# Slot 1 and last step in another order, step 0's first scores ahead of the maxima, batch 1's Q rows read in halves

**Profiler page.** One profiled execution on the slowest core, in us unless ns is written; L12 is line 12 of the kernel. 1 busy time (PEld: TensorE's weight loads), 2 busy tenths in 40 slices (PEclk: granted clock), 3 DMA queues, 4 the chain that ended last, 5 costly groups with the idle time before them and its releaser, 6 DMA issues.

```text
span 167.7 us, 4268 instructions
## 1 busy us (share of the span) xinstructions
PE 153.7 (92%) x1598; PEld 97.3 (58%) x1598; DVE 131.3 (78%) x313; ACT 113.6 (68%) x248; POOL 62.7 (37%) x114
## 2 busy tenths in 40 slices
PE   5977996999989899999999999999999979999693
PEld 5765663454546456555655555555566537656592
DVE  5787996797698969997997899799979923825762
ACT  3362466498998999877778777777777666584130
POOL 8748984533672695060025005200700160100100
PEclk9999999699999999999999999999999999999999
DMA  4668968776479628925500830291000001000021
GB/s 156 206 187 236 212 129 265 203 119 186 146 152 243 179 47 157 307 67 115 81 6 0 162 66 0 37 158 33 4 2 5 32 2 64 4 0 0 0 68 31
DMA packets 17797, 17.06 MB, mean 102 GB/s; under 512 B 1584, under 2 KB 16176, under 8 KB 17104
## 3 DMA queue, kind: packets, MB, share of 16 engines
q1 hardware_dynamic: 17422, 16.50, 41.3%
q10 hardware_dynamic: 354, 0.28, 0.5%
HBM read 9.24 MB, written 7.34 MB: 99 GB/s over the span
## 4 chain that ended last, share of the span: by engine, by line
PE 64%; DVE 11%; ACT 9%; issue 7%; POOL 5%; DMA 2%; ACTq 0%; POOLq 0%
PE score_bank L322 13%; PE pv_bank L398 12%; PE ffn_bank L457 4%; PE prep_bank L472 4%; PE max_bank L342 4%; DVE neg_max L967 4%; PE ffn_bank L460 4%; ACT probs L716 3%; PE post_bank L443 2%; DMA q_ops<-max_t 2%; PE post_bank L419 2%; PE ffn_bank L356 2%; PE ffn_bank L360 2%; PE post_bank L369 1%; ACT xn L749 1%
## 5 line engine op out<-in xcount | busy, mean ns | idle before, releaser
L967 DVE TENSOR_REDUCE neg_max<-max_bank 128x2 f32<-128x512 f32 x123 | 79.1, 685 | 13.6 <-PE max_bank L342 13.4
L716 ACT ACTIVATE probs<-score_bank 128x512 f32<-128x512 f32 x128 | 69.6, 599 | 11.8 <-PE score_bank L322 11.6
L322 PE MATMUL score_bank<-q_ops,k_ops 51*128 51x256 bf16 x256 | 41.6, 274 | 3.4 <-DMA q_ops<-max_t 1.8
L342 PE MATMUL max_bank<-k_ops,q_ops 49*128 49x256 bf16 x246 | 41.4, 275 | 0.3
L322 PEld LDWEIGHTS score_bank<-q_ops,k_ops 51*128 51x128 bf16 x256 | 18.9, 94 | 24.4 <-ACT probs L716 12.4
L398 PE MATMUL pv_bank<-probs,v_ops 128*32 128x256 f32 x480 | 32.9, 392 | 0.0
L1284 POOL TENSOR_TENSOR rstd<-var,minus_half 128x2 f32<-128x2 f32 x8 | 5.7, 707 | 55.5 <-DVE var L1064 55.5
L398 PEld LDWEIGHTS pv_bank<-probs,v_ops 128*32 128x32 f32 x480 | 12.8, 110 | 11.6 <-issue 6.7
L342 PEld LDWEIGHTS max_bank<-k_ops,q_ops 49*128 49x128 bf16 x246 | 16.0, 94 | 4.9 <-DVE neg_max L967 2.9
L806 ACT ACTIVATE tanh<-ffn_bank 128x256 f32<-128x256 f32 x17 | 6.5, 383 | 8.0 <-PE ffn_bank L460 8.0
L457 PE MATMUL ffn_bank<-xn_t,wff 128*128 128x256 f32 x36 | 11.4, 398 | 0.0
(11 more groups left out here) (157 smaller groups left out, 242.9 us busy)
## 6 DMA issues: line engine op xcount, KB each, us to landing
k_ops<-k_rows SPq DMA_DIRECT2D x7, 384.0 KB, 4.5
q_ops<-q_rows SPq DMA_DIRECT2D x7, 384.0 KB, 6.1
k_rows<-kq_parts SPq DMA_DIRECT2D x8, 192.0 KB, 3.0
q_rows<-kq_parts SPq DMA_DIRECT2D x8, 192.0 KB, 2.9
k_rows<-kq_parts SPq DMA_DIRECT2D x8, 128.0 KB, 2.6
q_rows<-kq_parts SPq DMA_DIRECT2D x8, 128.0 KB, 2.5
out<-x_all SPq DMA_DIRECT2D x7, 128.0 KB, 2.0
wff_int<-w_ff SPq DMA_DIRECT2D x1, 576.0 KB, 4.3
```

What stands on the lines that cost most here:

```text
L322: mm = pe.matmul(score_bank[k % 2][:, t * S:(t + 1) * S], rows(k_ops, b, ROWS)[:, k, t * P:(t + 1) * P], rows(q_ops, b, ROWS)[:, k, :], st ...
L342: mm = pe.matmul(bank_of_max(b, k)[:, t * S:(t + 1) * S], rows(q_ops, b, MAX_ROWS)[:, k, t * P:(t + 1) * P], rows(k_ops, b, MAX_ROWS)[:, k ...
L716: act.activation(probs[:, k % RING].rearrange("p t s -> p (t s)"), score_bank[k % 2][:, :], ACT.Exp, scale=SCALE).then_inc(probs_ready, 1)
L967: dve.tensor_reduce(neg_max[:, b % 2, :, k], bank_of_max(b, k)[:, :].rearrange("p (t s) -> p t s", t=TT), AX.X, ALU.max, negate=True).then ...
```

**Timings so far.**

| | before |
|---|---|
| time, median of 3 runs (lowest to highest) | 170.38 us (169.38 to 174.33) |
| time of the profiled execution | 169.66 us |
| its span | 167.7 us |
| TensorE busy (matmuls) | 153.7 us, 92% |
| VectorE busy | 131.3 us, 78% |
| ScalarE busy | 113.6 us, 68% |
| GpSimd busy | 62.7 us, 37% |
| chain that ended last | TensorE 64%, VectorE 11%, ScalarE 9%, issue 7%, GpSimd 5%, DMA 2% |

**Reference program.**

```python
x = x + xattn(layernorm(x), ctx, mask)
x = x + ffn(layernorm(x))
# xattn, for each head
scores = einsum('bhtd,bhsd->bhts', Q, K) / sqrt(8)     # masked with -inf
out = softmax(scores, axis=-1) @ V                     # then @ w_o.T
# ffn, hidden width 384, integer weights times 1/127
h = silu(x @ wg.T) * (x @ wu.T);  y = h @ wd.T
```

**Modification.** In slot 1 (the first batch's maxima and what runs beside them) the copy of the first eight maxima to `max_t` moves ahead of the copies of batch 3's K and Q; the shift is sent by SyncE, between two halves of batch 1's Q rows; the fill of `q_ops[1]` becomes two halves at earlier places. In step 0 the scores of heads 0 and 1 are made before the joint loop of scores and maxima, which is then two heads ahead in the scores; more `keep_warm` matmuls are put in. In steps 3 to 6 the down projection goes to other banks and is copied in halves. In the last step four banks take the scores (`bank_of_last`), the down projection of batch b-3 and b-2 moves behind the last attention projection, and the rings of `tanh`, `gated` and `hidden` have three places instead of two.

```diff
 V_RING = 6
 OUTPUTS_ON_POOL = 4
 PARTS_RING = 4
+GATED_RING = 3
+HIDDEN_RING = 3
 WEIGHT_SCALE = 1.0 / 127.0
 EPS = 1e-5
 ONES_PAIR = 1.0 + 0x3F80 / 2.0**23
         recip = sb("recip", [P, 4 * LANES, 2], F32)
         attn = sb("attn", [P, TT, 2, LANES, 2, DK], F32)
         attn_t = sb("attn_t", [P, S], F32)
-        tanh = sb("tanh", [P, 2, S], F32)
-        gated = sb("gated", [P, 2, S], F32)
-        hidden = sb("hidden", [P, 2, CH, S], F32)
+        tanh = sb("tanh", [P, GATED_RING, S], F32)
+        gated = sb("gated", [P, GATED_RING, S], F32)
+        hidden = sb("hidden", [P, HIDDEN_RING, CH, S], F32)
         x_in = [sem(f"x_in{i}") for i in range(4)]
...
                                                                           "part3_done"))
         k1_part3, q1_part3 = sem("k1_part3"), sem("q1_part3")
         max_part1, max_part2 = sem("max_part1"), sem("max_part2")
-        parts_cleared, down_copied, y_added = sem("parts_cleared"), sem("down_copied"), sem("y_added")
+        parts_cleared, down_half_done, down_half_copied = (sem(n) for n in ("parts_cleared", "down_half_done",
+                                                                            "down_half_copied"))
+        down_copied, y_added = sem("down_copied"), sem("y_added")
         block = ctx.enter_context(nc.Block())
         def bank_of_max(b, k):
-            return (max_bank[0], max_bank[1], score_bank[0])[k % 3] if b == 0 else max_bank[k % 2]
+            return (max_bank[0], max_bank[1], score_bank[1])[k % 3] if b == 0 else max_bank[k % 2]
+
+        def bank_of_last(k):
+            return (score_bank[0], score_bank[1], max_bank[0], max_bank[1])[k % 4]
         def rows(ops, b, n):
             first = HALF_ROWS * (b % 2)
...
             lo, hi = FIRST_READS[g]
             eng.dma_start(rows(ops, 0, SPREAD)[:, lo:hi].rearrange("r h s -> r (h s)"),
                           dram[0].ap()[:, S * lo:S * hi]).then_inc(landed[g], 16)
+
+        def half_from_dram(eng, g):
+            lo, hi = HALF * g, HALF * (g + 1)
+            eng.dma_start(rows(q_ops, 1, SPREAD)[:, lo:hi].rearrange("r h s -> r (h s)"),
+                          q_rows[1].ap()[:, S * lo:S * hi]).then_inc(q_half[g], 16)
         def spread_shift(eng, b, g):
             first = HALF_ROWS * (b % 2) + SHIFT_ROW
             from_dram(sp, 1, 1)
             sp.wait_ge(mask_ready, 1)
             spread_mask(sp, 1)
-            from_dram(sp, 1, 0)
-            sp.wait_ge(max_t_ready, 1)
+            sp.wait_ge(q_bounced[1], 16 * PARTS)
+            half_from_dram(sp, 0)
+            spread_shift(sp, 0, 0)
+            half_from_dram(sp, 1)
             sp.dma_start(x_all[:, 4:B], x[:, 4:B]).then_inc(x_in[3], 16)
             all_to_dram(2, 1)
             all_to_dram(2, 0)
...
                 if t == TT - 1:
                     mm.then_inc(scores_ready, 1)
+            def last_scores(k):
+                n = HEADS * LAST + k
+                if k < 2:
+                    pe.wait_ge(probs_ready, n - 1)
+                elif k < 4:
+                    pe.wait_ge(max_done, HEADS * B)
+                else:
+                    pe.wait_ge(probs_ready, n - 3)
+                if k % HALF == 0:
+                    pe.wait_ge(shift_spread[LAST][k // HALF], 16)
+                for t in range(TT):
+                    mm = pe.matmul(bank_of_last(k)[:, t * S:(t + 1) * S], rows(k_ops, LAST, ROWS)[:, k, t * P:(t + 1) * P],
+                                   rows(q_ops, LAST, ROWS)[:, k, :], start=True, stop=True)
+                mm.then_inc(scores_ready, 1)
+
             def max_scores(b, k, t):
...
                         pe.wait_ge(q_first[first[0]], 16)
                         pe.wait_ge(k_first[first[0]], 16)
                         pe.wait_ge(k_spread[0], 16)
-                    elif b > 0 and k == 0:
+                    elif b == 1 and k % HALF == 0:
+                        pe.wait_ge(q_half[k // HALF], 16)
+                    elif b > 1 and k == 0:
                         pe.wait_ge(q_spread[b], 16)
+                    if b > 0 and k == 0:
                         pe.wait_ge(k_spread[b], 32)
                 mm = pe.matmul(bank_of_max(b, k)[:, t * S:(t + 1) * S],
                                rows(q_ops, b, MAX_ROWS)[:, k, t * P:(t + 1) * P],
...
             def both(b, k):
                 for n in (k, k + 1):
                     for t in range(TT):
-                        scores(b, n, t)
+                        if b > 0:
+                            scores(b, n, t)
+                        elif n + 2 < HEADS:
+                            scores(b, n + 2, t)
                         if b < LAST:
                             max_scores(b + 1, n, t)
...
             keep_warm(8, pv_bank)
             pe.wait_ge(k_rest, 1)
             project_v(1, score_bank[0])
+            keep_warm(16, pv_bank)
             pe.wait_ge(v_ready, 1)
             turn_xn1(2, post_bank)
             keep_warm(10, pv_bank)
             pe.wait_ge(k_rest, 2)
+            pe.wait_ge(q_rest, 2)
             for k in range(HEADS):
                 max_head(0, k)
-                keep_warm_beside(6 if k in (0, 6, 7, 11, 12, 13, 14, 15) else 2, pv_bank)
+                keep_warm_beside(8 if k in (0, 6, 7, 11, 12, 13, 14, 15) else 2, pv_bank)
                 if k == 1:
                     pe.wait_ge(v_ready, 2)
                 if k == 4:
                 if k == 9:
                     pe.wait_ge(part1_done, 1)
                     project_kq(3)
+                    turn_max(0, 0, prep_bank)
                 if k == 8:
                     pe.wait_ge(v_ready, 3)
                     project_v(3, post_bank)
-                if k == 10:
-                    turn_max(0, 0, prep_bank)
-            pe.wait_ge(q_rest, 2)
+            scores(0, 0, 0)
+            scores(0, 0, 1)
+            keep_warm(8, pv_bank)
+            pe.wait_ge(max_done, HEADS - 1)
+            scores(0, 1, 0)
+            scores(0, 1, 1)
             pe.wait_ge(v_ready, 4)
-            keep_warm_beside(10, pv_bank)
-            pe.wait_ge(max_done, HEADS - 1)
-
             pe.wait_ge(parts_cleared, 1)
             for b in range(LAST):
                 both(b, 0)
...
                     else:
                         pe.wait_ge(x1_done, b - 1)
                     turn_max_wide(b, 1, post_bank)
-                    project_down(b - 3, 0, prep_bank[:, S:2 * S])
                     turn_xn2(b - 2, prep_bank)
+                    project_down(b - 3, 0, ffn_bank)
                     pe.wait_ge(max_t_ready, 2 * b + 2)
                     turn_pv(b - 1)
...
                     pe.wait_ge(x1_done, b)
                     project_v(b + 5, post_bank)
                 if b >= 3:
-                    project_down(b - 3, 1, prep_bank[:, S:2 * S])
+                    project_down(b - 3, 1, prep_bank)
                 if b >= 2:
                     pe.wait_ge(hidden_done, CH * (b - 2) + 2)
                     project_gate_up(b - 2, 2, ffn_bank)
             b = LAST
-            both(b, 0)
+            for k in range(4):
+                last_scores(k)
+            times_v(b - 1, 3, pv_bank)
             turn_xn2(b - 2, post_bank)
             pe.wait_ge(max_t_ready, 2 * b + 1)
             pe.wait_ge(down_copied, b - 3)
             turn_max(b, 1, prep_bank)
-            times_v(b - 1, 3, pv_bank)
-            both(b, 2)
+            last_scores(4)
+            last_scores(5)
             turn_pv(b - 1)
-            project_down(b - 3, 0, ffn_bank)
-            project_down(b - 3, 1, ffn_bank)
-            both(b, 4)
+            pe.wait_ge(hidden_done, CH * (b - 2))
+            project_gate_up(b - 2, 0, ffn_bank)
+            last_scores(6)
+            last_scores(7)
             turn_attn(b - 1)
-            pe.wait_ge(max_done, HEADS * B)
-            project_gate_up(b - 2, 0, max_bank[0])
-            both(b, 6)
+            times_v(b, 0, pv_bank)
             project_attn(b - 1)
-            project_gate_up(b - 2, 1, max_bank[1])
-            both(b, 8)
-            times_v(b, 0, pv_bank)
-            pe.wait_ge(y_done, 1)
+            last_scores(8)
+            last_scores(9)
+            pe.wait_ge(max_t_ready, 2 * b + 2)
+            project_gate_up(b - 2, 1, prep_bank)
+            last_scores(10)
+            last_scores(11)
+            times_v(b, 1, pv_bank)
+            pe.wait_ge(hidden_done, CH * (b - 2) + 1)
             project_gate_up(b - 2, 2, ffn_bank)
-            both(b, 10)
+            last_scores(12)
+            last_scores(13)
             turn_xn2(b - 1, post_bank)
-            times_v(b, 1, pv_bank)
-            both(b, 12)
+            pe.wait_ge(hidden_done, CH * (b - 2) + 2)
             times_v(b, 2, prep_bank)
-            both(b, 14)
+            last_scores(14)
+            last_scores(15)
             turn_pv_half(b, 0)
-            pe.wait_ge(hidden_done, CH * (b - 2) + 1)
-            project_gate_up(b - 1, 0, max_bank[0])
```

(173 more changed lines are left out.)

2 lines of the change are left out of this document (1 added, 1 removed).

**Outcome.** The edit saved 3.5% of the run time.

The changed kernel takes 164.72 us (median of 4, 163.98 to 164.99). The kernel before, run beside it, takes 171.81 us (median of 4, 169.38 to 174.33). The ratio is 0.965, with a 95% interval of 0.961 to 0.970. In the two later series of runs the kernel before has medians of 170.17 and 170.19 us, over 8 and 7 executions; against those the gain is 170.17 - 164.72 = 5.45 us, or 3.2%. Executions more than 1.5% above the fastest of their kernel count as slow, here 174.33 and 173.23 us of the kernel before; without them its median beside the changed kernel is 169.88 us and the gain 5.2 us. The profiled executions differ by 167.7 - 162.7 = 5.0 us of span.

What follows compares the result with a forecast made beforehand. It took the wait for the shift rows and a low clock to bound the start, TensorE the middle and most of the last step; 1.6 + 0.8 - 0.4 + 2.0 + 0.5 - 0.3 = 4.2 us gave 166.2 us, within 163.8 to 169.2.

Steps and rivals of the forecast that it cites:

- 2.0 us for matmuls of the down projection: Last step: 12 projections of 1.34 us and 6 of 0.67 us go behind the last attention projection; 2.0 us gained.
- 0.5 us for scores ahead of the transposes: Last step: four scores ahead of the transposes, which waited for a 1.59 us normalisation, bring 0.5 us.
- 0.3 us for new waits: Last step: new bank waits and a longer queue ahead of the last transpose cost 0.3 us.
- 1.6 us for an earlier shift: Start of step 0: shift copy issued about 0.6 us earlier, landed about 1 us faster; scores start some 1.6 us earlier.
- 0.8 us for the clock: From 27 to 43 us: 1.8 us of lost clock, half hidden by ScalarE and VectorE; 0.8 us gained without the idle gap.
- -0.4 us for keep-warm matmuls and held-back maxima: Start: more keep-warm matmuls, and scores that hold back batch 1's maxima, cost 0.4 us.
- The middle steps: Steps between the start and the last step: bound by TensorE, they should carry the early gain through; no term in the sum.
- The way to the other side: Early start lost in slot 1, projections ahead of the last transpose the new limit: 169.5 us; within 2% 0.39, slower 0.04.

**Why the prediction was right in its direction, and what it mis-sized.**

The forecast was 166.2 us in a range of 163.8 to 169.2, a gain of 4.2 us on 170.38. Measured were 164.72 us, a gain of 5.45 us on a kernel before of 170.17.

**The main cause, waits of TensorE in the last step, was named, and its total nearly right, in part by luck.** I had put the last step at 2.0 us for matmuls of the down projection that leave the stretch where TensorE is the limit and go behind the last attention projection, 0.5 us for scores ahead of the transposes, less 0.3 us for new waits: 2.2 us. With the last step alone put back the kernel took 167.15 us, 2.43 us more than the changed kernel (2.1 without its highest execution). In the traces TensorE's idle time there fell from 3.26 to 0.90 us, with the same work. The terms were off both ways. The 2.0 us stood for 18 matmuls, but only 12 left, 1.34 us: ahead of the last attention projection there were 18 of the down projection before, and 6 still are. The 0.5 us was too little: both waits at the transposes are gone, 0.95 + 0.20 = 1.15 us. From the step's first score to the last attention projection the kernel became 21.73 - 19.12 = 2.61 us shorter, about the 1.34 + 1.15; behind it 9.44 - 9.35 = 0.09 us longer, though 1.34 us more of matmuls run there, since they fill a wait of 1.64 us for VectorE.

One part of this was run alone: with one down projection (12 matmuls, 1.34 us) moved back to the first third of the step, where TensorE is never idle, the kernel took 165.68 us, 0.96 us more, and the step was 1.1 us longer. Half of these matmuls had filled the wait behind the last attention projection, the other half had covered ScalarE's copy ahead of it, where 0.47 us of waiting came back. That the 0.95 and 0.20 us went with the scores and the product with V ahead of the transposes was read from the traces and not run alone. The trace agrees: in the kernel before, the exponentials that a product with V reads had ended at 133.27 us, but it stood behind the transpose that waited until 135.87 us, and started at 136.43; in the changed kernel it stands ahead of that transpose and starts 1 us after the step's first score, not 2.1.

**The start was over-sized, and its terms were wrong one by one.** I counted 1.6 us for an earlier shift (the row maxima that the first scores wait for), 0.8 us for the clock and -0.4 us for keep-warm matmuls and held-back maxima, 2.0 us in all; with the start put back the kernel took 165.59 us, so it is worth 0.87 us. The term that failed is the 1.6 us. The shift did come sooner: it was issued 7.80 us after the first maxima matmul in place of 8.45, landed at least 3.65 - 2.12 = 1.5 us faster, and the first score started 26.78 - 25.48 = 1.3 us earlier. But with the old start and its idle stretch filled with 30 matmuls of the identity, the kernel took 164.59 us, the same as with the new start (164.72). So the start's gain at the end is no more than that of TensorE's clock, which fell to 0.50 for some 3.5 us behind 1.8 us of idleness: filling that idle stretch alone brought 1.7 us in the kernel before (170.17 to 168.46 us) and 1.0 us in the changed one with its old start (165.59 to 164.59), where I had 0.8.

The traces show where the earlier shift is lost. Between these two kernels that end alike, the first exponential is 1.5 us earlier with the new start (25.91 against 27.40 us), but VectorE's maxima of batch 1 begin no earlier (27.59 against 27.49 us), because VectorE is then still at those of batch 0, and step 1 begins 0.23 us earlier. That the maxima, and not the scores, set the length of step 0 is read from these rows and not run alone. Part of VectorE's lateness is that the new start has its first maxima matmul later: at 14.95, 15.02, 15.15 and 15.56 us in its four profiles, and at 14.52 to 14.88 in the four with the old start. The new start puts 16 keep-warm matmuls and one more wait ahead of it, and TensorE sits idle for 0.24 to 0.55 us just before it. My 0.4 us stood for such costs.

The Trainium skill's rule bears on the clock: it is gated between 1.2 and 2.4 GHz by how busy TensorE has been (TensorE: Matmul & The Clock Gate, "What's actually happening"). The trace agrees, with 1.00 before and 0.50 after the idle stretch.

**The middle steps were left out of the sum.** I had them carry the early gain through and add nothing; between the first product with V of step 1 and the last step's first score the lead grew from 0.95 to 2.48 us. Two causes are read from traces. The first half of the down projection no longer waits for VectorE's last hidden chunk: with it put back first, this stretch took 83.53 us and not 82.68, 0.85 us more, though the kernel's time, 164.79 us, did not tell. And the copy of the maxima one exponential earlier took ScalarE out of the chain at the start of step 3, where 4.12 us became 3.65. Together they make 1.3 us of the 1.5; the rest is open. This missing term is more than the 1.2 us by which the gain of 4.2 us was too small; the over-sized start went the other way. The three parts, 0.87, 1.5 and 2.43 us, come to 4.8 of the measured 5.45 us (in the traces 0.95 + 1.53 + 2.52 = 5.0). The rest is not assigned; the longer low clock in about half of the executions of the kernel before may be in it, which no run here shows.

**The way to the other side came only in part.** I had feared that the early start is lost in the first slot, where ScalarE is nearly full, and that the pile of projections ahead of the last transpose becomes the new limit. The early start was lost, but at VectorE in step 0, and the full clock remained. The pile does make the last transpose late, by about 0.3 us: its input is ready at 154.34 us and it runs at 154.66. That is the 0.3 us allowed for it.

**What to carry to other kernels.**

When an engine is 92% busy, what is left to gain lies in its few waits: list each idle stretch with what ended it, and look for work with no deadline that can be put in it. Work taken from a stretch with no idle time and put into one that waits is worth nearly its full length: here 1.34 us of matmuls left the one and made the other 0.09 us longer. Look at what such work covered where it stood: half a projection ahead of the last attention projection hid a copy of 0.47 us. An idle stretch of TensorE can cost twice, itself and a lower clock behind it, so fill it with throw-away matmuls first and measure that alone: here it gave as much as the whole re-ordering of the start. And an input that comes earlier need not bring anything to the end: here VectorE, with the maxima of the same step, was no sooner.

**What was not expected of the hardware.**

An idle stretch of 1.8 us brought TensorE's clock to 0.50, and not at once: the clock stood at 1.00 from 27 to 29 us, with TensorE busy again, and was 0.50 from 29 to about 32.5 us. Not every idle stretch did so: the 1.64 us in the last step of the kernel before left the clock at 1.00 (134.32 to 165.40 us), and so did the 1.38 us behind a late transfer in step 0 of another run (1.00 in each microsecond from 29 to 36). How much clock was lost differed between executions of the same kernel: the mean clock was 0.99 in about half of them and 0.98 in the others, and their medians lie 1.1 us apart (169.8 and 170.9 us; 0.9 us without the two highest). With the idle stretch filled it was 0.997 to 1.00 in all five.
